# A graph transformer kernel: attention projection moved ahead of the sparse product, weight halving shared out, scatters and zero fills moved

## What was changed

- `prepare`: the zero fills of the three weight matrices go out last, from ScalarE's queue, after the edge sets, in pieces of 1024 elements where they were 256; nothing in `prepare` waits for them. The 24 products that make the layer norm's mean run here, between the degree products.
- `linear_kv`: GpSimd halves the first four items and the two items of the next stage; ScalarE and VectorE halve the twelve between them. GpSimd scatters 14 groups behind each of seven half-sets of edges. The high half of the normed rows is stored to DRAM (`xln_s`).
- `linear_out`: the low half of the rows is added to `xln_s` by a DMA. GpSimd scatters 6 groups behind each of 8 items, the joins leave this stage, and the count matrix is zero filled by one DMA over 128 partitions.
- `out0` now comes before `sparse`: it adds the attention projection, with the last 14 scatters and the two joins behind its items, and the loads of the joined matrix wait at its end. `sparse` comes next, with its rows read back from `xln_s`.
- Count scatters: 16 in `sparse`, 8 at the start of the int8 stage, 48 in `vh`, 88 in `fa` (before 16, 16, 48 and 80 in `sparse`, `out0`, `vh`, `fa`).

```diff
...
+                    sp.dma_start(bcol[:, :, :], a["bias_cols"]).then_inc(consts_in, 16)
                     for n in range(4):
                         sp.dma_start(x_t[:, 2 * n:2 * n + 2, :], a["x_t"][:, 2 * n:2 * n + 2, :]).then_inc(x_tiles_in[n], 16)
-                    sp.dma_start(bcol[:, :, :], a["bias_cols"]).then_inc(consts_in, 16)
-                    sp.wait_ge(keyed, 1)
-                    sp.dma_start(key_s, rows_f[:, 0:2 * EP]).then_inc(keys_out, 16)
-                    sp.wait_ge(zeroed, 1)
-                    for w in w_flat:
-                        sp.dma_start(w[0:D * D, :].rearrange("(p r f) o -> p r (f o)", p=P, f=256),
-                                     ed.zeros.rearrange("p (r f) -> p r f", r=1).broadcast_to([P, D * D // P // 256, 256]))\
-                          .then_inc(w_zeroed, 16)
-                    sp.wait_ge(keys_out, 16)
-                    sp.wait_ge(counted, 1)
-                    for n in range(2):
-                        ed.load_set(sp, n)
                     sp.wait_ge(consts_in, 32)
 
                 @block.vector
                 def _(dve):
                     link = Chain(dve, "p_link")
-                    dve.memset(ed.zeros, 0.0).then_inc(zeroed, 1)
+                    dve.memset(zero_rows, 0.0).then_inc(zeroed, 1)
                     dve.memset(col[:, :, :], 1.0)
                     dve.memset(dcolq[:, :], 1.0)
...
-                    last.then_inc(counted, 1)
+                        if n == 3:
+                            last.then_inc(counted, 1)
+                        pe.wait_ge(consts_in, 32)
+                        pe.wait_ge(x_tiles_in[n], 16)
+                        for k in (2 * n, 2 * n + 1):
+                            for c in range(3):
+                                pe.matmul(setA[:, c, :], mean_of, x_t[:, k, CH * c:CH * c + CH], start=(k == 0), stop=(k == KT - 1))
 
                 @block.scalar
                 def _(act):
+                    act.wait_ge(keyed, 1)
+                    act.dma_start(key_s, rows_f[:, 0:2 * EP]).then_inc(keys_out, 16)
                     act.wait_ge(deg_in, 1)
                     act.activation(root, deg, ACT.Sqrt).then_inc(rooted, 1)
+                    act.wait_ge(keys_out, 16)
+                    act.wait_ge(counted, 1)
+                    for n in range(2):
+                        ed.load_set(act, n)
+                    act.wait_ge(x_tiles_in[3], 16)
+                    act.wait_ge(zeroed, 1)
+                    for w in w_flat:
+                        act.dma_start(w[0:D * D, :].rearrange("(p r f) o -> p r (f o)", p=P, f=D),
+                                      zero_rows.rearrange("p (r f) -> p r f", r=1).broadcast_to([P, KT, D])).then_inc(w_zeroed, 16)
...
-                last.then_inc(wide, 1)
+                sources = [sum_row] + [x_t[:, k, :] for k in unsummed]
+                if mean_made:
+                    pe.sem_inc(wide, 1)
+                else:
+                    for n, source in enumerate(sources):
+                        for c in range(3):
+                            last = pe.matmul(setA[:, c, :], mean_of, source[:, CH * c:CH * c + CH],
+                                             start=(n == 0), stop=(n == len(sources) - 1))
+                    last.then_inc(wide, 1)
                 for g in range(KT // 2):
                     pe.wait_ge(paired, g + 1)
...
-                    ed.add_weights(pool, range(W_SHARE * h, W_SHARE * h + W_SHARE))
+            PAIRS = 8
+            cast = sem(name + "_item_cast")
             with nc.Block(name) as block:
                 @block.sync
                 def _(sp):
                     for stage in before:
                         stage.run("sync", sp)
                     stream_load(sp, a["l0_kv"], 16, ITEM, raw_in, split, 4, then)
+                    sp.dma_start(xln_s.rearrange("k p f -> p k f"), rh[:, :, 0:NT].bitcast(F32)).then_inc(rows_out, 16)
+                    sp.wait_ge(rows_out, 16)
 
                 @block.gpsimd
                 def _(pool):
-                    stream_split(pool, name, 16, ITEM, raw_in, split, tiles, lambda i, q: i * 20 + (q // 2) * 10 + 10, 4,
-                                 before=before, then=then, beside=lambda n: beside(pool, n))
+
+                    def halve(n, q, size, cast_no, split_sem):
+                        pool.wait_ge(raw_in[q % 2], 16 * (n // 2 + 1))
+                        pool.tensor_copy(wh[:, q, 0:size], raw[:, q % 2, 0:size]).then_inc(pool_cast, 1)
+                        pool.wait_ge(pool_cast, cast_no)
+                        pool.tensor_tensor(wl[:, q, 0:size], raw[:, q % 2, 0:size], wh[:, q, 0:size].bitcast(F32),
+                                           ALU.subtract).then_inc(split_sem, 1)
+
+                    carried["next"] = 2
+                    pool.sem_inc(split, LEAD)
+                    for n in range(SLOTS):
+                        if n == SLOTS - 1:
+                            for stage in before:
+                                stage.run("gpsimd", pool)
+                            pool.wait_ge(w_zeroed, 16 * CHAINS)
+                        halve(n, n, ITEM, n + 1, split)
+                    for h in range(PAIRS - 1):
+                        pool.wait_ge(halves_done, h + 1)
+                        ed.add_weights(pool, range(W_LKV * h, W_LKV * h + W_LKV))
+                    pool.wait_ge(tiles, 90)
+                    for q in range(2):
+                        halve(16 + q, q, ITEM, SLOTS + q + 1, split)
 
                 @block.tensor
...
+
+                        if at in (1, 4) and 1 <= h < PAIRS - 1:
+                            n = 2 * h + 2 + (at > 1)
+                            act.wait_ge(raw_in[n % 2], 16 * (n // 2 + 1))
+                            act.wait_ge(tiles, TT * h + 2 * TT)
+                            act.copy(wh[:, n % SLOTS, :], raw[:, n % 2, :]).then_inc(cast, 1)
+
...
+                    def split_item(h, at):
+
+                        if at in (1, 4) and 1 <= h < PAIRS - 1:
+                            n = 2 * h + 2 + (at > 1)
+                            dve.wait_ge(cast, n - SLOTS + 1)
+                            dve.tensor_tensor(wl[:, n % SLOTS, :], raw[:, n % 2, :], wh[:, n % SLOTS, :].bitcast(F32),
+                                              ALU.subtract).then_inc(split, 1)
+
                     def edges_after(i, tile):
+                        split_item(2 * i + tile // TT, tile % TT)
                         if tile in AT:
...
-                    for w in (0, 1):
-                        sp.dma_start(cnt_flat[12540 * 64 * w:12540 * 64 * w + 12540 * 64, :].rearrange("(p r f) o -> p r (f o)", p=64, f=Z_ROW),
-                                     ed.zeros[0:64, 0:Z_ROW].rearrange("p (r f) -> p r f", r=1).broadcast_to([64, 60, Z_ROW]))\
-                          .then_inc(c_zeroed, 16)
-                    stream_load(sp, a["l0_q"], 8, ITEM, raw_in, split, 2, then, late=(w_joined, 16 * (CHAINS - 1)))
-                    sp.wait_ge(c_zeroed, 32)
+                    sp.wait_ge(zeroed, 1)
+                    sp.dma_start(cnt_s[:, :, :].rearrange("j p f -> p j f"),
+                                 zero_row.rearrange("p (j f) -> p j f", j=1).broadcast_to([P, TT, NT])).then_inc(c_zeroed, 16)
+                    stream_load(sp, a["l0_q"], 8, ITEM, raw_in, split, 2, then)
+                    sp.wait_ge(c_zeroed, 16)
                     sp.dma_start(cnt_flat[0:114 * 11 * (NT + 1), :].rearrange("(p r f) o -> p r (f o)", p=114, f=NT + 1)[:, :, 0:1],
                                  ones[0:114, 0:11].rearrange("p (r f) -> p r f", f=1), allow_slow_non_contiguous=True)\
                       .then_inc(c_zeroed, 16)
-                    sp.wait_ge(c_zeroed, 48)
+                    for k in range(EARLY_ROWS):
+                        sp.wait_ge(store2[k % 2], 16 * (k // 2 + 1) + 16)
+                        sp.dma_start(early_row(k), att_s[k]).then_inc(rows_back, 16)
+                    sp.wait_ge(c_zeroed, 32)
+                    sp.wait_ge(rows_back, 16 * EARLY_ROWS)
 
                 @block.gpsimd
                 def _(pool):
-                    W_FROM, W_SHARE = 7 * 16, 8
-
-                    def beside(n):
-
-                        if n < 6:
-                            ed.add_weights(pool, range(W_FROM + W_SHARE * n, min(W_FROM + W_SHARE * n + W_SHARE, ET)))
...
-                                pool.wait_ge(w_added[c], 16 * ((ET + CHAINS - 1 - c) // CHAINS))
-                            if m > 1:
-                                pool.wait_ge(w_joined, 16 * (m - 1))
-                            pool.dma_start(w_rows[0], w_rows[m], accum_op=ALU.add, max_dma_last_dim=4096).then_inc(w_joined, 16)
-
+                    pool.dma_start(xln_s.rearrange("k p f -> p k f"), rl[:, :, 0:NT].bitcast(F32), accum_op=ALU.add).then_inc(rows_joined, 16)
                     stream_split(pool, name, 8, ITEM, raw_in, split, used, lambda i, q: i * 2 + q + 1, 2, slots=2, then=then,
```

(144 more changed lines are left out.)

10 lines of the change are left out of this document (2 added, 8 removed).

## What the kernel has to compute

```python
edge_index = jnp.stack([src, dst])
xn = _layernorm(x, axis=-1)
x = x + _L0_gnn_ref(xn, edge_weight, L0_gnn_bias, edge_index) + _L0_mix_ref(xn[None], L0_mix_Wq, L0_mix_Wk, L0_mix_Wv, L0_mix_Wo, L0_mix_bo)[0]
x = x + _L0_ffn_ref(_layernorm(x, axis=-1)[None], L0_ffn_rhs)[0]
...
# _L0_gnn_ref
W = jnp.zeros((OUTDIM, INDIM), dtype=nnz_weight.dtype).at[row, col].add(nnz_weight)
return x @ W.T + bias
...
# _L0_mix_ref, per head
q = jax.nn.elu(q) + 1.0
k = jax.nn.elu(k) + 1.0
k_sum = k.sum(axis=2)
z = jnp.einsum('bhnd,bhd->bhn', q, k_sum)[..., None] + EPS
kv = jnp.einsum('bhnd,bhne->bhde', k, v)
out = jnp.einsum('bhnd,bhde->bhne', q, kv) / z
return out @ Wo + bo
```

## Where the time went without the edit

| | before |
|---|---|
| median of 3 runs | 2973.98 us (2967.29 to 2987.82) |
| the profiled execution | 2984.63 us, span 2982.5 us |
| mean granted TensorE clock | 0.858 |
| TensorE busy | 75% of the span |
| GpSimd busy | 46% |
| VectorE busy, ScalarE busy | 34%, 17% |
| weight scatters (line 208) | 160, 2036 ns each, 325.8 us busy, 239.6 us idle before them |
| GpSimd high half, low half of an item (lines 372, 374) | 1406 ns, 2316 ns |

### Profiler output for the unedited kernel

One profiled execution on the slowest core, in us unless ns is written; L12 is line 12 of the kernel. 1 busy time (PEld: TensorE's weight loads), 2 busy tenths in 40 slices (PEclk: granted clock), 3 DMA queues, 4 the chain that ended last, 5 costly groups with the idle time before them and its releaser, 6 DMA issues. The chain is left out here.

```text
span 2982.5 us, 34127 instructions
## 1 busy us (share of the span) xinstructions
PE 2246.4 (75%) x12813; PEld 2028.9 (68%) x12813; DVE 1026.7 (34%) x1382; ACT 500.8 (17%) x842; POOL 1358.1 (46%) x778
## 2 busy tenths in 40 slices
PE   3566676455559973657999888888859898399997
PEld 2566576444449973547998666666639898398997
DVE  2643434132310338844111444444460310411111
ACT  0311111111100101111001333333320102122221
POOL 0457777544226520366665888877512310011211
PEclk9688888777779985768999999889989996599999
DMA  8034343756572200113424676766433215768873
GB/s 286 18 65 80 64 74 62 110 32 28 72 237 43 43 14 0 42 36 116 95 36 142 218 234 207 227 211 211 138 134 126 86 57 168 323 194 309 271 239 57
DMA packets 267403, 380.77 MB, mean 128 GB/s; under 512 B 144792, under 2 KB 197295, under 8 KB 260275
## 3 DMA queue, kind: packets, MB, share of 16 engines
q1 hardware_dynamic: 94410, 258.69, 26.4%
q0 software_dynamic: 142976, 37.59, 11.6%
q10 hardware_dynamic: 29928, 83.32, 8.5%
HBM read 238.63 MB, written 148.60 MB: 130 GB/s over the span
## 5 line engine op out<-in xcount | busy, mean ns | idle before, releaser
L73 PE MATMUL ps<-rh,wh 128*128 128x418 f32 x1344 | 498.1, 371 | 215.4 <-POOL wl L374 142.1
L73 PE MATMUL ps<-wh,rh 128*128 128x256 f32 x1280 | 371.3, 290 | 148.4 <-POOL wl L374 115.9
L74 PE MATMUL ps<-rl,wh 128*128 128x418 f32 x1344 | 482.8, 359 | 0.0
L75 PE MATMUL ps<-rh,wl 128*128 128x418 f32 x1344 | 481.5, 358 | 0.0
L216 POOL DMA_INDIRECT cnt_flat<-edge_counts x160 | 325.2, 2032 | 251.9 <-DMA cnt_flat<-edge_counts 199.2
L208 POOL DMA_INDIRECT w_flat<-edges_scratch x160 | 325.8, 2036 | 239.6 <-DMA w_flat<-edges_scratch 174.6
L73 PEld LDWEIGHTS ps<-rh,wh 128*128 128x128 f32 x1344 | 261.5, 195 | 231.2 <-issue 162.2
L74 PE MATMUL ps<-wl,rh 128*128 128x256 f32 x1280 | 368.8, 288 | 0.0
L75 PE MATMUL ps<-wh,rl 128*128 128x256 f32 x1280 | 368.6, 288 | 0.0
L73 PEld LDWEIGHTS ps<-wh,rh 128*128 128x128 f32 x1280 | 250.8, 196 | 150.5 <-issue 137.9
L74 PEld LDWEIGHTS ps<-rl,wh 128*128 128x128 f32 x1344 | 262.1, 195 | 9.4 <-issue 5.9
(11 more groups left out here) (287 smaller groups left out, 3505.0 us busy)
## 6 DMA issues: line engine op xcount, KB each, us to landing
raw<-moe SPq DMA_DIRECT2D x64, 512.0 KB, 5.2
moe_hi<-wh SPq DMA_DIRECT2D x64, 512.0 KB, 2.6
moe_lo<-wl SPq DMA_DIRECT2D x64, 512.0 KB, 4.0
expert_high<-moe_hi SPq DMA_DIRECT2D x16, 1376.0 KB, 16.0
expert_low<-moe_lo SPq DMA_DIRECT2D x16, 1376.0 KB, 20.0
w_flat<-edges_scratch SPq DMA_DIRECT2D x3, 4096.0 KB, 28.8
expert_high<-moe_hi SPq DMA_DIRECT2D x8, 1536.0 KB, 24.9
expert_low<-moe_lo SPq DMA_DIRECT2D x8, 1536.0 KB, 28.7
```

What stands on the lines that cost most here:

```text
L73: pe.matmul(out, lh, rh, start=first, stop=False)
L74: pe.matmul(out, lh, rl, start=False, stop=False)
L75: return pe.matmul(out, ll, rh, start=False, stop=last)
```

## Timing with the edit

The kernel now needs 3.6% less time.

The changed kernel takes 2866.97 us (median, 2860.12 to 2877.17) against 2975.45 us for the kernel before; the ratio is 0.9635, 95% interval 0.959 to 0.968. The forecast was 2810 us in a range of 2750 to 2880. So the direction and the range held, but the gain is 109 us where the sum had 170 before its discount for contention.

The account below looks back on a forecast made before the run. The prediction took GpSimd to bound the kernel from `linear_kv` to the end of `linear_out`. Its terms, 117 + 95 - 35 - 7 = 170 us, less some for contention, gave 2810 us, range 2750 to 2880.

Parts of the forecast that it names:

- the sum: Whole kernel: gains of 117 and 95 us, less 35 and 7, make 170 us, less some for contention.
- GpSimd bounds the kernel: From `linear_kv` to the end of `linear_out`, GpSimd was claimed to set the time, with halvings between its scatters.
- key and value stage: `linear_kv`: end near 412 us instead of 529, scatters at 2.6 us each; gain about 117 us, earlier start included.
- query stage: `linear_out`: 230 us instead of 325, end near 640, as both joins leave and the zero fill is quicker; gain 95.
- 115.9 and 131.3 us: TensorE's waits for GpSimd's halvings: 115.9 us in `linear_kv` and 131.3 us in `linear_out`.
- A start 35 us earlier: `prepare` to `linear_kv`: no wait behind zero fills, mean already made, layer norm beginning near 38 us; gain about 35 us.
- The adding DMA: `linear_out`: a 5 MB DMA that adds stands ahead of the scatters and holds them perhaps 40 us.
- The projection stage: `out0` 150 us with 14 scatters and both joins, then `sparse` 125: 275 against 240, a loss of 35 us.
- Extra count scatters: Stages after the two products: the added count scatters cost under 10 us, entered as 7 in the total.

## Afterwards

### Why the range held and the sum did not

The main cause of the gain is the order of the two products. The start of the sparse product is set by one serial chain on GpSimd, 160 scatters of edge weights and two DMAs that join the matrices. In the kernel before, the chain let the sparse product start at 857 us, and two products of 240 us together stood behind that point; after the change it starts at 873 us and only the sparse product is behind it, 114 us, since the projection runs while the chain ends. 16 us later and 127 us less to do give 111 us, and the kernel became 109 us faster (ratio 0.9635). With all scatters and joins put back ahead of the projection, and everything else of the change kept, 84 of the 109 us were lost (ratio 0.9917, 2961.01 us). The other 24 or so come with the chain's earlier start: in that kernel the first scatter comes at 146 instead of 175 us.

Step by step, as the prediction put it:

- That GpSimd bounds the kernel from the key and value stage to the end of the query stage was right, from the first scatter on. The prediction had put beside this the 115.9 and 131.3 us for which TensorE waited for halvings. Those were not the price: with GpSimd halving the key and value items again, 87.9 us of such waits came back, and the time rose by 0.6%, 18 us, which is hardly clear of noise (27 us in the trace).
- A start 35 us earlier was forecast. It gained 27 to 29, first scatter to first scatter. The stage with the layer norm began at 46.7 us and not at 38.
- The key and value stage was to end near 412 us; it ended at about 451 with its last halving. This is the larger of the two mis-sized terms. Its own parts (from 138 us, 255 of scatters, 8 of halvings) add up to 401 and not to 412. The start was 10 us late, and the 98 scatters took 294 us, 3.03 each, where 2.6 had been read off. Of the difference some 15 us are in the reading: a pair of halvings stretches the chain by 6.8 us and not by 8, so the kernel before had 2.76 a scatter beside its halvings. Some 18 us came with another part of the change: with GpSimd halving these items again, a scatter still took 2.94 beside the halvings. Only the last 9 us are waits that a halving had covered before. The waits stand between 148 and 372 us, with the DMA engines 54 to 58% busy with edge sets, items and rows; from 372 to 443 us, with 19%, one scatter followed the other every 2.3 us without a wait. Which of the transfers it is was not tried. During that last stretch TensorE is idle, for 85.2 us in all.
- The query stage was to take 230 us and took 236, but the parts named for it do not give 230: 325, less two joins of 27, and 40 for the DMA that adds 5 MB, leave 311, with a quicker zero fill of no stated size. The traces show what filled the gap. From the last scatter to the end of this stage 85 us passed before and 11 after. Before, its first ten scatters waited 28.7 us beside the old zero fills. And the slow last 28 of the 160 scatters all stood in this stage before, while 14 of them now stand beside the projection. The last of these was missed by the prediction, so the 230 came out in part by luck, and what it saved here returned one stage later.
- The adding DMA was given 40 us, without a row that shows such a DMA; the fourth scatter behind it waited 40.35. Without that DMA the products ended 29 us earlier in the trace, and 14.6 us of waits stayed, beside a zero fill. The Trainium skill, "DMA: Bandwidth & Descriptors", section "SWDGE vs HWDGE vs iDMA", ties accumulation during a DMA to those that GpSimd issues; this kernel's adding DMAs and its scatters do all go out from GpSimd, and the 29 us are what that cost here.
- The projection stage was to take 150 us and the sparse one 125; they took 185 and 118. This is the other mis-sized term. The last 14 scatters took about 7.5 us each beside the projection, 98 us of the 185; the prediction gave them no price, and at its 2.6 us they would be 36. One thing that makes them slow is shown: their edges lie outside the matrix and are all added to spare slots in neighbouring words. With the slots 4 KB apart the same scatters took 4.5 us, the chain's first join came 87 us earlier and the kernel took 2791.64 us (ratio 0.9363). The rest was not tried by itself: they now stand beside the loads of x and of rows, and in the kernel before, where those loads are not, scatters to slots 4 KB apart took 2.6 us.
- The Trainium skill, "DMA: Bandwidth & Descriptors", section "Issuing engines are not separate DMA queues", says that DMAs started from any engine run on the same 16 DMA engines and interleave. The trace fits this: the scatters go out from GpSimd and x and the rows from ScalarE, the DMA engines were 78% busy in this stage, and with the slots apart the last 14 scatters still waited 20.9 us for their DMAs.
- Extra count scatters later were to cost under 10 us: the stages behind the products take 1871 us after (2858.3 less 987) and 1884 before (2982.5 less 1098.3). No cost is seen, but this part varies from 1871 to 1895 us over the profiled executions of the changed kernel and its variants, so a cost of that size would not show.

The step that failed is the sum over stages: it gave each stage a length of its own. It took the query stage's 95 us as gained and the projection's 35 as lost, and the two products together took 300 us where it had 275. All the stages share one chain, and moving scatters from one to the next moves time with them. The chain did not shorten, it grew: from the first scatter to the first join it took 615 us before and 662 after. The first 98 scatters took 14 us less, since halvings left them. The next 34 took 19 more, with the adding DMA among them. The last 28 took 36 more, and the wait for the last of them 5. A forecast from the chain, with the prediction's own figures, would have been: start 35 us earlier, 48 of halvings out, 40 of the adding DMA in, so the matrix ready 43 us earlier, and 115 us less behind it (240 less 125), which is 158. That is nearer to the 109 than 170, for the right reason; the chain's slow parts, by which the matrix was ready 16 us later and not 43 earlier, were missed in either form.

### What to carry to other kernels

Where one engine runs a serial chain through several stages, do not add up stages: ask when the chain delivers, and how much work stands behind that point. Moving independent work ahead of a wait for the chain was worth 84 us here; sparing TensorE, the engine beside it, 87.9 us of waits was worth 18 to 27. And look at the rate along the chain, not at its mean: in the changed kernel the last 28 of the 160 scatters took 7.2 us each and the first 98 took 3.0, in large part for a reason that lay in the addresses. Once the chain is short enough the engine beside it takes over: with the spare slots 4 KB apart TensorE ended the projection some 14 us after the joined matrix was ready.

### What the runs showed of the hardware

- Indirect DMAs that add 125 single words are slow where all the words are neighbours in DRAM: 5.9 us from one to the next in the kernel before, and 2.7 with the words 4 KB apart, three chains in flight, the same number of words. This alone is worth about 4% of the time in the kernel before and 2.8% in the changed one. Why neighbours are slow was not tried.
- Indirect DMAs behind a large DMA that GpSimd issued waited for about as long as it took: the fourth scatter waited 40.35 us, until about the time when the 5 MB had landed (45.8 us from issue). Without the large DMA 14.6 us of waits remained, beside a zero fill from another engine. The DMA engines were 92 to 99% busy in this stretch, so whether it was the order in the queue or the shared DMA engines was not separated.
- TensorE was granted its full clock, 2.4 GHz, from 148 to 300 us of the changed kernel, where it was busy for 150 of the 152 us, and 0.77 to 0.84 in the kernel before from 175 to 525 us, where its waits left it busy for 24 to 36 of every 50 us. While it stood idle from 372 to 443 us the rows show 0.50, the lower level of 1.2 GHz. Two stretches of the changed kernel and one of the kernel before, in the view per stretch (the last three figures are clock, DMA share and GB/s):

```profile
148.00:200.00 52.00, 51.25 (x432) 51.05 (x433) 37.02 (x57) 12.39 (x29) 36.23 (x17) 1.00 0.54 117
372.00:443.00 71.00, 0.00 (x0) 0.00 (x0) 0.00 (x0) 0.00 (x0) 61.55 (x32) 0.50 0.19 1
```

```profile
175.00:225.00 50.00, 24.19 (x205) 23.79 (x203) 17.83 (x31) 2.62 (x7) 38.63 (x20) 0.77 0.35 54
```
